# The last chunk's MLP of a DLRM tower in two batches of one tile

## The edit

Tiles 14 and 15, the two of the last chunk, go through the MLP one by one, as batches number 7 and 8 (`LAST`), each with products of 128 columns in place of 256. The pairs of tile 14 are read as soon as its own Gram products are stored, into memory of a table whose lookups are over, and their high and low parts lie in memory of two more such tables.

```diff
     c = CHUNKS - 1
+    LAST = c + 1
     plan += spread(turns(2 * c)[:-1], hot_items(c, -LATE_STEPS)) + turns(2 * c)[-1:] + grams(2 * c)
-    plan += turns(2 * c + 1) + grams(2 * c + 1)
-    plan += [("split_high", c - 1), ("split_low", c - 1)] + mlp(c - 1, 1) + mlp(c - 1, 2) + mlp(c - 1, 3)
-    plan += [("last_split", k) for k in slices]
-    plan += [("mlp", c, 1, m, k) for k in slices for m in range(M1)] + mlp(c, 2) + mlp(c, 3)
+    plan += [("dense_split", c)] + turns(2 * c + 1) + grams(2 * c + 1) + [("dense_split", LAST)]
+    plan += [("split_high", c - 1), ("split_low", c - 1)] + mlp(c - 1, 1)
+    plan += [("split_high", c), ("split_low", c)] + mlp(c - 1, 2) + mlp(c - 1, 3)
+    plan += mlp(c, 1) + mlp(c, 2) + mlp(c, 3) + [("last_split", k) for k in range(KP)]
+    plan += [("mlp", LAST, 1, m, k) for k in slices for m in range(M1)] + mlp(LAST, 2) + mlp(LAST, 3)
+
+    def tiles_of(n):
+        return [TILES * n + tl for tl in range(TILES)] if n < CHUNKS - 1 else [NT - 1 - (LAST - n)]
+
+    def columns(n):
+        return slice(0, CHUNK) if n < CHUNKS - 1 else slice((n - LAST + 1) * P, (n - LAST + 2) * P)
...
+        last_pairs = tab_lo[UNITS[1][0]][:].bitcast(F32).rearrange("p c d -> p (c d)")[:, 0:KP * CHUNK].rearrange(
+            "p (k b) -> p k b", k=KP)
+        last_hi, last_lo = (tab_hi[t][:].rearrange("p c d -> p (c d)")[:, 0:(KP + 1) * CHUNK].rearrange(
+            "p (k b) -> p k b", k=KP + 1) for t in UNITS[1])
...
-        def mlp_bank(c, layer, m):
-            if c == CHUNKS - 1 and layer == 1 and m >= 2:
-                return ps_turn[m % 2][:].rearrange("p f b -> p (f b)")[:, 0:CHUNK]
-            return ps_mlp[(MLP_GROUPS * c + group_index(layer, m)) % 2][:, 0:CHUNK]
+        def mlp_bank(n, layer, m):
+            wide = len(tiles_of(n)) * P
+            if n == LAST and layer == 1 and m >= 2:
+                return ps_turn[m % 2][:].rearrange("p f b -> p (f b)")[:, 0:wide]
+            return ps_mlp[(MLP_GROUPS * n + group_index(layer, m)) % 2][:, 0:wide]
...
+            def read_last(tl):
+                if tl == 0:
+                    sp.wait_ge(hot_used, len(hot_steps))
+                sp.wait_ge(stored[tl], 64 * CHUNKS)
+                of = cells_of(CHUNKS - 1).rearrange("(k e i) -> e k i", k=BLOCKS, i=FOURS)
+                for k, at, cell, n in lines:
+                    sp.dma_start(last_pairs[at:at + n, k, tl * P:(tl + 1) * P].rearrange("r (k i) -> r k i", k=4),
+                                 of[cell:cell + (n - 1) * (F + 1) + 1:F + 1, tl * 4:(tl + 1) * 4, :]).then_inc(
+                                     tile_up if tl == 0 else last_up[k], 16)
...
                 if kind == "gram" and what[1] == GBANKS - 1:
                     store_cells(what[0])
-                    if what[0] % TILES == TILES - 1:
+                    if what[0] // TILES == CHUNKS - 1:
+                        read_last(what[0] % TILES)
+                    elif what[0] % TILES == TILES - 1:
                         read_pairs(what[0] // TILES)
...
-                    for part, (w, of) in enumerate(((w1_hi, x_hi), (w1_hi, x_lo), (w1_lo, x_hi))):
-                        last = nc.tensor.matmul(ps, w[0:r, k, m * P:(m + 1) * P], of[0:r, k, :],
+                    hi, lo = hi_of(c), lo_of(c)
+                    for part, (w, of) in enumerate(((w1_hi, hi), (w1_hi, lo), (w1_lo, hi))):
+                        last = nc.tensor.matmul(ps, w[0:r, k, m * P:(m + 1) * P], of[0:r, k, cols],
                                                 start=k == KD and part == 0, stop=k == KP - 1 and part == 2)
...
-                    last = nc.tensor.matmul(ps, w2[:, k, m * P:(m + 1) * P], h1[:, k, :],
+                    last = nc.tensor.matmul(ps, w2[:, k, m * P:(m + 1) * P], h1[:, k, cols],
                                             start=k == 0, stop=k == M1 - 1)
```

More of the change, by code:

```diff
@@ L234, in build, with pairs_of, hi_of, lo_of @@
         y = sb("y", [1, CHUNK], F32)
+        last_pairs = tab_lo[UNITS[1][0]][:].bitcast(F32).rearrange("p c d -> p (c d)")[:, 0:KP * CHUNK].rearrange(
+            "p (k b) -> p k b", k=KP)
+        last_hi, last_lo = (tab_hi[t][:].rearrange("p c d -> p (c d)")[:, 0:(KP + 1) * CHUNK].rearrange(
+            "p (k b) -> p k b", k=KP + 1) for t in UNITS[1])
+        def pairs_of(n):
+            return pairs if n < CHUNKS - 1 else last_pairs
+        def hi_of(n):
+            return x_hi if n < CHUNKS - 1 else last_hi
+        def lo_of(n):
+            return x_lo if n < CHUNKS - 1 else last_lo
         half_cells = [cells[0:VP, n, :, :].rearrange("p c i -> p (c i)") for n in range(2)]
@@ L280, in build @@
         pairs_up = sem("pairs_up")
+        tile_up = sem("tile_up")
         last_up = [sem(f"last_up{k}") for k in range(KP)]
@@ L350, in dense_of, with dense_to @@
             return x[:, slot(t), :, 0].rearrange("d (i s) -> d s i", s=4)
-        def dense_to(to, tl):
-            return to[:, KD, tl * P:(tl + 1) * P].rearrange("d (s i) -> d s i", s=4)
+        def dense_to(to, t):
+            return to[:, KD, t % TILES * P:(t % TILES + 1) * P].rearrange("d (s i) -> d s i", s=4)
         def cells_of(c):
@@ L382, in read_pairs, with store_y @@
                     sp.dma_start(pairs[at:at + n, k, :].rearrange("r (k i) -> r k i", k=BLOCKS),
[L383 to L388, removed]
+                                 of[cell:cell + (n - 1) * (F + 1) + 1:F + 1, :, :]).then_inc(pairs_up, 16)
+            def read_last(tl):
[7 more added lines that the diff above has]
+                                     tile_up if tl == 0 else last_up[k], 16)
+            def store_y(n):
+                sp.wait_ge(mlp_out, MLP_GROUPS * (n + 1))
+                first, last = tiles_of(n)[0], tiles_of(n)[-1]
+                sp.dma_start(out[first * P:(last + 1) * P, :].rearrange("b o -> o b"), y[:, columns(n)]).then_inc(y_stored, 16)
             def load_table(n):
@@ L439, in _ @@
                     store_y(what[0])
-            sp.wait_ge(y_stored, 16 * CHUNKS)
+            sp.wait_ge(y_stored, 16 * (LAST + 1))
         @block_.gpsimd
@@ L522, in mlp_product @@
                 n = MLP_GROUPS * c + g
-                last_chunk = c == CHUNKS - 1
-                ps = mlp_bank(c, layer, m)
+                ps, cols = mlp_bank(c, layer, m), columns(c)
                 if k == (KD if layer == 1 else 0) and n >= 2:
-                    if not (last_chunk and layer == 1):
+                    if not (c == LAST and layer == 1):
                         pe.wait_ge(mlp_out, n - 1)
@@ L536, in mlp_product @@
                             pe.wait_ge(w1_ready, KP + 1)
-                    elif m == 0 and (k == 0 or last_chunk):
+                    elif m == 0 and (k == 0 or c == LAST):
                         pe.wait_ge(x_ready, c + 1 + k)
                     r = slice_rows(k)
-                    for part, (w, of) in enumerate(((w1_hi, x_hi), (w1_hi, x_lo), (w1_lo, x_hi))):
-                        last = nc.tensor.matmul(ps, w[0:r, k, m * P:(m + 1) * P], of[0:r, k, :],
+                    hi, lo = hi_of(c), lo_of(c)
+                    for part, (w, of) in enumerate(((w1_hi, hi), (w1_hi, lo), (w1_lo, hi))):
+                        last = nc.tensor.matmul(ps, w[0:r, k, m * P:(m + 1) * P], of[0:r, k, cols],
                                                 start=k == KD and part == 0, stop=k == KP - 1 and part == 2)
@@ L550, in mlp_product @@
                     pe.wait_ge(mlp_out, MLP_GROUPS * c + M1 + k + 1)
-                    last = nc.tensor.matmul(ps[0:1, :], w3[:, k:k + 1], h2[:, k, :],
+                    last = nc.tensor.matmul(ps[0:1, :], w3[:, k:k + 1], h2[:, k, cols],
                                             start=k == 0, stop=k == M2 - 1)
@@ L621, in split_input @@
             def split_input(c):
-                if c:
-                    act.wait_ge(mlp_ready, MLP_GROUPS * (c - 1) + M1)
[L624 to L631, removed]
+                if c == CHUNKS - 1:
+                    act.wait_ge(hot_used, len(hot_steps))
+                    act.wait_ge(tile_up, 16 * len(lines))
+                else:
+                    if c:
+                        act.wait_ge(mlp_ready, MLP_GROUPS * (c - 1) + M1)
+                    act.wait_ge(pairs_up, 16 * len(lines) * (c + 1))
@@ L632, in split_dense @@
+                copy(hi_of(c)[0:KR, 0:KP, columns(c)], pairs_of(c)[0:KR, :, columns(c)]).then_inc(x_hi_ready, 1)
+            def split_dense(c):
+                if c >= CHUNKS - 1:
+                    act.wait_ge(hot_used, len(hot_steps))
+                elif c:
+                    act.wait_ge(mlp_ready, MLP_GROUPS * (c - 1) + M1)
+                for t in tiles_of(c):
+                    last = copy(dense_to(hi_of(c), t), dense_of(t))
                 last.then_inc(dense_hi_ready, 1)
             def split_slice(k):
-                c = CHUNKS - 1
@@ L636, in split_slice @@
[L636 to L642, removed]
+                act.wait_ge(last_up[k], 16 * per_slice)
```

(25 more changed lines are left out.)

## The computation

```python
e = stack([tbl_f[ids[:, f]] for f in range(26)], axis=1)    # 2048 x 26 x 128, float32
combined = concatenate([dense[:, None, :], e], axis=1)        # 2048 x 27 x 128
inter = einsum('bfd,bgd->bfg', combined, combined)
flat = inter[:, iu, ju]                                        # 351 pairs, f < g
h = concatenate([dense, flat, dense], axis=1)                  # 607
h = maximum(h @ W1 + b1, 0)                                    # 512
h = maximum(h @ W2 + b2, 0)                                    # 256
y = h @ W3                                                     # 1
```

## The kernel as it stood

| | kernel before |
|---|---|
| time, median of 3 runs | 413.35 us (411.07 to 414.69) |
| time of the profiled execution | 412.26 us |
| span of the profiled execution | 410.4 us |
| granted TensorE clock, mean of the span | 0.938 |
| TensorE busy (matmuls) | 347.7 us, 85% |
| GpSimd busy | 282.7 us, 69% |
| VectorE busy | 217.0 us, 53% |
| ScalarE busy | 158.3 us, 39% |
| last Gram products, in the chain of waits | 374.00 to 379.57 us |
| MLP of the second-to-last chunk, from its first split on | 380.02 to 393.67 us |
| reading of the last chunk's pairs, issues | 383.9 to 390.3 us |
| MLP of the last chunk, from its first product on | 395.67 to 408.27 us |

### Its profile

The page is one execution under the profiler, slowest core; times in us unless marked ns, Lnnn a source line. Parts: engine busy times, 40 slices in busy tenths (PEclk is TensorE's granted clock), DMA queues, the critical chain, the costliest instruction groups (busy, mean ns, idle before and its releaser), DMA issues.

```text
span 410.4 us, 9788 instructions
## 1 busy us (share of the span) xinstructions
PE 347.7 (85%) x4060; PEld 323.5 (79%) x4060; DVE 217.0 (53%) x446; ACT 158.3 (39%) x282; POOL 282.7 (69%) x284
## 2 busy tenths in 40 slices
PE   0197796987899799979999699999999879957877
PEld 0197696977889699879989699799989778956765
DVE  0397686776527573567437473477447651631110
ACT  2246343433335252443425252354335322552323
POOL 5787777777777777777777777777777777770000
PEclk9998986998999899998999699999999989995889
DMA  4997495456314752476334562356244721241300
GB/s 108 261 258 154 122 209 143 89 135 143 80 47 120 134 130 65 76 139 138 86 63 113 139 126 58 74 136 155 71 77 111 165 75 53 88 103 38 66 7 0
DMA packets 52867, 44.66 MB, mean 109 GB/s; under 512 B 33420, under 2 KB 44948, under 8 KB 52824
## 3 DMA queue, kind: packets, MB, share of 16 engines
q0 software_dynamic: 8832, 18.11, 16.7%
q1 hardware_dynamic: 34408, 16.76, 16.6%
q10 hardware_dynamic: 9584, 9.18, 12.8%
HBM read 38.04 MB, written 5.98 MB: 107 GB/s over the span
## 4 chain that ended last, share of the span: by engine, by line
PE 56%; POOL 24%; issue 10%; DMA 4%; ACT 3%; DVE 2%; POOLq 0%; ACTq 0%; DVEq 0%
POOL rows L459 24%; PE ps_hot L496 22%; PE ps_gram L516 11%; PE ps_mlp L541 10%; PE ps_mlp L547 6%; PE ps_turn L482 5%; DMA rows<-in_tbl,idx 3%; PE ps_mlp L551 2%; DVE x_lo L733 1%; ACT x_hi L570 1%; DMA idx<-in_ids 1%; PE ps_turn L541 1%; ACT x L570 1%; POOLq L201 0%; ACT y L570 0%
## 5 line engine op out<-in xcount | busy, mean ns | idle before, releaser
L459 POOL DMA_INDIRECT rows<-in_tbl,idx x276 | 281.8, 1021 | 86.8 <-issue 81.4
L706 DVE TENSOR_SCALAR onehot<-ids_b,row_no 125x512 fp32r<-125x512 int32 (+1 forms) x326 | 143.6, 484 | 85.7 <-PE ps_hot L496 84.8
L496 PE MATMUL ps_hot<-onehot,tab_hi 125*128 125x256 f32 x588 | 167.9, 316 | 24.5 <-DVE onehot L706 24.5
L496 PE MATMUL ps_hot<-onehot,tab_lo 125*128 125x256 f32 x588 | 156.7, 297 | 0.0
L496 PEld LDWEIGHTS ps_hot<-onehot,tab_hi 125*128 125x128 f32 x588 | 121.5, 207 | 30.4 <-issue 14.5
L496 PEld LDWEIGHTS ps_hot<-onehot,tab_lo 125*128 125x128 f32 x588 | 121.8, 207 | 0.2
L516 PE MATMUL ps_gram<-x 128*54 128x54 f32 x2048 | 62.5, 221 | 13.8 <-issue 9.4
L516 PEld LDWEIGHTS ps_gram<-x 128*54 128x54 f32 x2048 | 58.4, 137 | 18.6 <-issue 11.3
L346 DVE COPY cells<-ps_gram 54x432 f32<-54x432 f32 x64 | 39.0, 611 | 52.4 <-PE ps_gram L516 43.2
L482 PE MATMUL ps_turn<-ident,rows 128*128 128x128 f32 x292 | 47.5, 286 | 16.3 <-DMA rows<-in_tbl,idx 13.3
L570 ACT ACTIVATE x<-ps_hot 128x256 f32<-128x256 f32 (+2 forms) x54 | 33.6, 673 | 60.8 <-PE ps_hot L496 57.5
(11 more groups left out here) (40 smaller groups left out, 126.2 us busy)
## 6 DMA issues: line engine op xcount, KB each, us to landing
ids_b<-in_ids_t ACTq DMA_DIRECT2D x31, 256.0 KB
gram_scratch<-cells SPq DMA_DIRECT2D x64, 91.1 KB
rows<-in_tbl,idx POOLq DMA_INDIRECT x276, 2.5
pairs<-gram_scratch SPq DMA_DIRECT2D x96, 26.0 KB
x<-in_tbl SPq DMA_DIRECT2D x3, 448.0 KB
ids_b<-in_ids_t ACTq DMA_DIRECT2D x8, 128.0 KB
rows<-in_r_dense_output SPq DMA_DIRECT2D x16, 64.0 KB
w<-in_tbl SPq DMA_DIRECT2D x2, 448.0 KB
```

What stands on the lines that cost most here:

```text
L459: pool.indirect_dma_start(rows[:, t % 2, row_slot[f], :], None, tables[f - 1], bass.IndirectOffsetOnAxis(ap=idx[:, t, f - 1:f], axis=0)).t ...
L496: last = nc.tensor.matmul(ps_hot[unit % 2][:, j, :], tab[0:VP, s, :], onehot[0:VP, n % OH_BUFS, j, :], start=(s == 0 and part == 0 and j = ...
L706: nc.vector.tensor_scalar(onehot[0:VP, n % OH_BUFS, 0:many, :], ids_b[0:VP, unit % IDS_BUFS, 0:many, :], row_no[UNIT_STEPS[u]][0:VP, s:s + ...
```

## Expected

TensorE was taken to bound the last 30 us. Fixed costs about cancelled the removed wait, layer 1 added 15 us, and less small savings in the evictions about 13.5 us were added: 427 us, range 411 to 429.

## On the chip

New time over old: 1.0058, so slower.

The change made the kernel slightly slower: 414.36 us in the median of 20 runs (411.84 to 417.25) against 412.68 us for the kernel before, a ratio of 1.0058 with a 95% interval from 1.0032 to 1.0084. On another occasion it took 1.0092 of the kernel before (1.0059 to 1.0126).

The account below looks back on a forecast made before the run.

Parts of the forecast that it names:

- the price of a narrow product: Last chunk's layer 1: a 128-column product was put at 0.23 us, 11 us per batch, 22 for both, 15 more than before.
- The support for the higher price: For layer 1's narrow products: four 128-column transposes at clock 0.50 took 1.11 us, 0.28 each, the nearest rows found.
- The 6.43 us: Last chunk's layer 1 in the kernel before, taken as 48 products of 256 columns, to become 96 of 128.
- the prediction's rival case: Layer 1: narrow products keep 0.06 us each at full clock, both batches take 6 us, kernel 413 us; no separate chance.
- The wait taken off the path: Ahead of the last chunk's MLP: 2.0 us behind y and the splits, which earlier reading and splitting can remove.
- The fixed costs: Around the last MLPs: a second set of turnarounds and the dense rows' split, about even with the wait removed.
- Layer 2: In the last chunk's MLP: halves per batch, from 3.72 to about 1.9 us, twice, so nothing is won.
- The second run of the last layer: In the added second set of turnarounds: the last layer costs about 0.9 us, besides about 0.5 us waiting for y.
- The split of the dense rows: On ScalarE, ahead of the second-to-last MLP: adds about 0.35 us.

## Looking back

### Why the prediction was right or wrong

The forecast was 427 us, slower by about 13.5 us, with a 55% chance of over 1%; the change made the kernel slower by 0.6%, 1.7 us. The measured 414.36 us lies inside the stated range of 411 to 429, but far from its middle. The direction and the outline of the mechanism (layer 1 does not halve when its columns do) were right; the price of a narrow product, on which the sum rests, was not.

**The main cause of the outcome.** Layer 1 of the last chunk is 48 products of 128 weight columns (its outputs) each, with the rows of the batch as moving columns. At full clock such a product takes 0.112 us with 128 moving columns against 0.119 with 256. Two batches make 96 of them: 5.5 and 5.7 us, in place of 7.7 us in one batch that ran its first 3.3 us at half clock. That adds 3.5 us; the wait ahead of the layer, which the change takes away, gives back 1.5. The doubled products are shown apart from everything else by two kernels that read and split the pairs early and run one batch: with 48 wide products the time was 0.9955 of the kernel before (0.9921 to 0.9989), with the same products issued as 96 narrow ones it was 1.0043 (1.0015 to 1.0071), and the stretch from the end of the second-to-last chunk's MLP to the end of the span grew from 13.58 to 17.89 us.

**What sets the 0.112 us.** With 192, 160, 96, 64 and 32 moving columns a product took 0.110 to 0.112 us; with 96 and 64 weight columns at 128 moving ones it took 0.085 and 0.061, and with 32 no less, 0.060. So the pace is that of the weights, which are loaded for each product, until the moving side is the longer one. The Trainium skill, page TensorE: Matmul & The Clock Gate, section LDWEIGHTS, gives the time of a load as its columns over 1.2 GHz; estimates by it are 107, 80 and 53 ns for 128, 96 and 64. The spacing of the products in the traces agrees to within 8 ns at full clock. At half clock the narrow product took 0.213 us, twice as long; there the measurement decides.

**The step that failed: the price of a narrow product.** The prediction took 0.23 us, the rate of layer 2 at 128 columns, so 11 us per batch and an added 15 us for layer 1. Measured was 0.112 us, 5.5 and 5.7 us per batch, and layer 1 added 3.5 us. The rate is right for layer 2 itself, which took 1.85 us for eight products of 128 columns, 0.231 each; but layer 2 is in plain float32 and layer 1 in float32r, and at 256 columns the two stood at 0.465 and 0.12 us already in the kernel before. Had the wide product's 0.12 us been taken as the ceiling of the narrow one's, 96 would have made 11.5 us, 3.8 more than before. The support for the higher price was four transposes of 128 columns at 0.28 us each. They stood at a clock of 0.50, and the row holds the tail of the last one; at a clock of 1.00 eight such transposes of the kernel before (from 364.55 us on) took 1.09 us, 0.136 each. The 6.43 us that the prediction set against its 22 hold 41 of the 48 products; the whole layer took 7.7 us.

That the kernel ended near the 413 us of the prediction's rival case is luck: there the narrow products were to take 0.06 us each, 6 us for both batches, and they took 11.2 us. Other terms brought the time near it: the wait that is gone gave back 1.5 us, and the layer that was replaced had taken 1.3 us more than the 6.43 us read.

**The wait taken off the path.** The prediction saw 2.0 us between the last two MLPs of the kernel before, behind y and the splits, and expected about 0.5 us to come back as a wait for y between the batches. That was right: 0.46 us stands there now, 1.54 us were won.

**What was left out: the clock.** After those 2.0 us the kernel before ran some 15 products at half clock, 0.213 us in place of 0.119, which cost it about 1.4 us. The change, without the wait, ran all of its last layer 1 at a clock of 1.00. The prediction had shown the stretch's clock of 0.73 and given it no term. With the wait and the narrow products together, in the kernel before with nothing but its last layer 1 in halves of 128 columns, the clock was at 0.50 for nearly all of the layer's 20 us and the time rose to 1.0383 of the kernel before (1.0311 to 1.0454). The same 96 products without the wait held a clock of 1.00.

**The fixed costs.** Layer 2 was forecast to halve and did (3.72 to 1.85 and 2.07 us). The second run of the last layer was forecast at about 0.9 us and took 0.85 with its waits; as the first became shorter too, the two cost 0.5 us more than the one before. The split of the dense rows ahead of the second-to-last MLP took 0.42 us, 0.33 net, against 0.35. That these come out about even with the wait removed was close: all terms but layer 1 sum to -1.05 us behind the second-to-last chunk's MLP, and to +0.33 in it.

**Where the intended gain went.** It is there: early reading and splits with one wide batch took 409.17 us against 411.19 us for the kernel before on that occasion, 2 us less. The second batch gave it back: 5.6 us by the traces (4 to 6 us by the medians), 4.3 of them in layer 1's products and 1.3 in the rest of the second batch.

What stays open: between executions the second-to-last chunk's MLP ran its layer 1 in 5.65 us or in about 7.16 us, according to the clock that it met: 7.15 us in the kernel before, 5.65 us in the kernel that differs from it only behind that layer, in the halves of the last one. That is 1.5 us in single spans which no part of the change explains; the traces' sums above start behind it, the medians may hold some of it.

### What to carry to other kernels

Before cutting a matmul's moving side in two, find what sets its pace: where a load of weights goes with every product, half the columns can take the same time, and the work then doubles with the number of products. Take the start-to-start time of products of like shape and type, at the clock that the stretch will have, and not the rate of another type or the duration of a short row at another clock. An early start of the inputs can be had without splitting the batch; try the two parts of such a change apart.

### What the runs showed of the hardware

At full clock a float32r product with 128 weight columns took 0.110 to 0.112 us with 32, 64, 96, 128, 160 and 192 moving columns alike, and 0.119 us with 256. At half clock it took 0.213 us, with 128 moving columns as with 256. Where two such products in a row used the same weights, each still had a load of its own, 94 loads for 94 products.

In the kernel before with its last layer 1 in halves, 20 us of back-to-back narrow products followed a wait of 2.0 us; the clock fell to 0.50 in their first microsecond and stayed there to their end, with TensorE shown as busy throughout; after the same wait the wide ones of the kernel before stood at 0.99 after 3.3 us. The same narrow products, entered at a clock of 1.00, kept it for 10.7 us. In the kernel whose first batch's layer 1 has 128, 96, 64 and 32 moving columns in turn, the clock was 0.52 in the layer 2 right behind them, with TensorE shown as busy between; that layer took 3.52 us in place of 1.85. What decides this no run here shows.
